# Latent attention of a transformer tower: row maxima from one pass of scores, transposed probabilities from a second

**Profiler page.** One profiled execution on the slowest core, in us unless ns is written; L12 is line 12 of the kernel. 1 busy time (PEld: TensorE's weight loads), 2 busy tenths in 40 slices (PEclk: granted clock), 3 DMA queues, 4 the chain that ended last, 5 costly groups with the idle time before them and its releaser, 6 DMA issues. The chain is left out here.

```text
span 5084.1 us, 101063 instructions
## 1 busy us (share of the span) xinstructions
PE 4659.6 (92%) x31792; PEld 3261.0 (64%) x31792; DVE 3348.4 (66%) x6096; ACT 2729.3 (54%) x7318; POOL 1831.5 (36%) x1348
## 2 busy tenths in 40 slices
PE   4789999779999999999999999999999868884999
PEld 2467777546666666666666666666666646663666
DVE  4466666567777777777777777777777556665222
ACT  1233333257776677677767776676676533332222
POOL 1000000055555555555555555555555223332000
PEclk9899999889999999999999999999999978986999
DMA  0000000131112111211121112111211020000000
GB/s 17 0 14 12 12 12 12 40 112 32 32 32 88 32 36 34 86 34 34 32 88 32 32 32 88 32 32 33 64 34 34 23 98 13 12 8 20 4 6 6
DMA packets 139151, 177.82 MB, mean 35 GB/s; under 512 B 27047, under 2 KB 116762, under 8 KB 137180
## 3 DMA queue, kind: packets, MB, share of 16 engines
q1 hardware_dynamic: 138332, 176.68, 12.3%
q0 software_dynamic: 768, 0.53, 0.0%
HBM read 99.01 MB, written 20.99 MB: 24 GB/s over the span
## 5 line engine op out<-in xcount | busy, mean ns | idle before, releaser
L1117 PE MATMUL lt_a<-lt_wqkv,lt_xsT 128*128 (+1 forms) x2304 | 1106.2, 603 | 2.6 <-ACT lt_xsT L1330 2.6
L1620 POOL TENSOR_TENSOR lt_turn_s<-lt_raw,lt_rot_s 128x512 f32<-128x512 f32 x384 | 661.6, 1744 | 1046.9 <-DVE lt_ss L1460 1046.9
L1117 PEld LDWEIGHTS lt_a<-lt_wqkv,lt_xsT 128*128 128x128 f32 x2304 | 401.4, 191 | 312.0 <-issue 296.3
L1368 ACT ACTIVATE lt_sm<-lt_sm,lt_minus_max 128x128 f32<-128x128 f32 x1536 | 594.1, 396 | 1.1
L1625 POOL TENSOR_TENSOR lt_rn<-lt_ss,lt_minus_half 128x16 f32<-128x16 f32 x192 | 560.6, 2920 | 0.0
L1117 PE MATMUL lt_o<-lt_w,lt_yT 128*128 128x341 f32 x1536 | 482.8, 458 | 14.7 <-ACT lt_yT L1389 14.7
L1338 ACT ACTIVATE lt_raw<-lt_a 128x512 f32<-128x512 f32 x384 | 228.3, 594 | 444.2 <-PE lt_a L1117 441.5
L1458 DVE TENSOR_REDUCE lt_ss<-lt_turn_s 128x16 f32<-128x1024 f32 x192 | 233.4, 1216 | 305.9 <-issue 165.2
L621 ACT ACTIVATE ma_probs<-ma_s,ma_bias 128x128 f32<-128x128 f32 (+7 forms) x256 | 189.9, 742 | 413.3 <-DVE ma_bias L568 413.3
L1117 PEld LDWEIGHTS lt_o<-lt_w,lt_yT 128*128 128x128 f32 x1536 | 288.0, 193 | 177.9 <-issue 48.8
L508 PE MATMUL ma_s<-kT_all,ma_qz 128*128 (+3 forms) x768 | 326.0, 536 | 38.0 <-ACT ma_probs L621 28.9
(11 more groups left out here) (256 smaller groups left out, 9445.7 us busy)
## 6 DMA issues: line engine op xcount, KB each, us to landing
lt_v_back<-lt_v SPq DMA_DIRECT2D x192, 256.0 KB, 2.9
lt_wqkv<-in_ffn_wqkv SPq DMA_DIRECT2D x6, 3072.0 KB, 14.4
lt_xs<-tower_rows SPq DMA_DIRECT2D x192, 64.0 KB, 1.8
lt_x<-tower_rows SPq DMA_DIRECT2D x96, 128.0 KB, 2.0
tower_rows<-lt_out_tile SPq DMA_DIRECT2D x96, 128.0 KB, 1.7
ma_qz<-qT_all SPq DMA_DIRECT2D x64, 128.0 KB, 2.2
lt_w<-in_ffn_w SPq DMA_DIRECT2D x6, 1364.0 KB
lt_trig<-in_trig SPq DMA_DIRECT2D x48, 128.0 KB, 2.1
```

Source lines behind the costliest of these rows:

```text
L1117: return nc.tensor.matmul(out, lhsT, rhs, start=start, stop=stop)
L1368: last = nc.scalar.activation(tile, tile, ACT.Exp, bias=minus_max[b][:, r, e, i:i + 1], accum_out=total[:, r, e, i:i + 1])
L1620: last = nc.gpsimd.tensor_tensor(turn_s[:, half, :, first:first + H2], raw[b][:, half, :, other:other + H2], rot_s[:, half, first:first + ...
```

**Timings so far.**

| what | value |
|---|---|
| time, median of 3 runs | 5085.06 us (5081.99 to 5087.28) |
| the profiled execution | 5085.85 us, span 5084.1 us |
| PE busy over the span | 4659.6 us (92%) |
| DVE busy | 3348.4 us (66%) |
| ACT busy | 2729.3 us (54%) |
| POOL busy | 1831.5 us (36%) |
| first and last start of a score matmul of the attention | 270.5 us, 954.8 us |

**Reference program.**

```python
q = jnp.concatenate([q_content, q_rope], axis=-1)
k = jnp.concatenate([k_content, k_rope], axis=-1)
scale = 1.0 / jnp.sqrt(jnp.float32(q.shape[-1]))
scores = jnp.einsum('bhqd,bhkd->bhqk', q, k) * scale
causal = jnp.tril(jnp.ones((Tx, Tx), dtype=bool))
scores = jnp.where(causal[None, None], scores, jnp.float32(-jnp.inf))
attn = jax.nn.softmax(scores, axis=-1)
out = jnp.einsum('bhqk,bhkd->bhqd', attn, v)
```

**Modification.** The attention works with two passes over the scores. The first makes them with queries on the partitions, as before, in chunks of up to 512 keys; VectorE adds the causal block and takes negated row maxima into a column of `minus_max` (tiles of more than 512 keys have two halves, joined at the end of the pair). TensorE transposes that tile, ScalarE copies it to `max_rows`, and 16 small DMAs write its rows into row 48 of each head's transposed queries; row 48 of the transposed keys holds ones. The second pass makes the scores with keys on the partitions, now with the maximum subtracted; ScalarE takes the exponent into `pT`, GpSimd zeroes what lies above the diagonal, and TensorE multiplies with the values stationary, the 4 combinations of head and half of the queries at 4 strips of 32 output partitions. At the end of a pair the output is copied, transposed back and divided. A head's operands take 64 partitions now, not a zero-padded 128, with three banks for each pass, and the loop over pairs is unrolled. The old functions of `mla_attend`, go; the diff shows what replaces them.

```diff
@@ -171,7 +171,10 @@
             nc.vector.memset(minus_half[:, :], -0.5)
             nc.vector.memset(v_all[:, :, :, :], 1.0)
             for b in range(NB):
-                nc.vector.memset(packed[b][:, :, :, :], 0.0)
+                nc.vector.memset(packed[b][:, 0, :, :], 0.0)
+                nc.vector.memset(packed[b][:, 1, :, 0:CONT + ROPE], 0.0)
+                nc.vector.memset(packed[b][:, 1, :, CONT + ROPE:CONT + ROPE + 1], 1.0)
+                nc.vector.memset(packed[b][:, 1, :, CONT + ROPE + 1:SLOT], 0.0)
...
+    CHUNK = 512
+    PER = CHUNK // P
+    MAX_ROW = 48
+    LANES = 3
+    S_CHUNKS = [(qt, c) for qt in range(TILES) for c in range(qt // PER + 1)]
+    T_CHUNKS = [(kt, c) for kt in range(TILES) for c in range(kt // PER, TILES // PER)]
+    N = len(S_CHUNKS)
+    assert len(T_CHUNKS) == N and TILES == 2 * PER
+    LAST_OF = [max(n for n in range(N) if T_CHUNKS[n][0] == kt) for kt in range(TILES)]
+    LAG = N + 6
+    STEPS = ITERS * N
...
+        minus_max = [sb(f"minus_max{j}", [P, P]) for j in range(2)]
+        first_half = [sb(f"first_half{j}", [P, 2, PER]) for j in range(2)]
+        max_rows = [sb(f"max_rows{j}", [2 * TILES, P]) for j in range(2)]
+        pT = [[[sb(f"pT{e}{c}{j}", [P, CHUNK]) for j in range(2)] for c in range(2)] for e in range(2)]
+        oT = sb("oT", [P, CHUNK])
+        rec = sb("rec", [P, PER, 4])
+        s_bank = [pb(f"s{j}") for j in range(LANES)]
+        t_bank = [pb(f"t{j}") for j in range(LANES)]
+        o_bank = pb("o")
+        turn_bank = pb("turn")
...
+        def seen(n):
+            qt, c = S_CHUNKS[n]
+            return c * CHUNK, min((qt + 1) * P - c * CHUNK, CHUNK)
+        def asking(n):
+            kt, c = T_CHUNKS[n]
+            first = max(kt * P, c * CHUNK)
+            return first, (c + 1) * CHUNK - first
+        def own_blocks_up_to(i):
+            return (i // N) * TILES + sum(own_block(n) for n in range(i % N + 1))
+        def steps(seen_step, asking_step, key_tile_done, maxima_done, pair_done):
+            for i in range(STEPS + LAG + N):
+                if i < STEPS:
+                    seen_step(i // N, i % N)
+                a = i - 2
+                if 0 <= a < STEPS and a % N == N - 1:
+                    maxima_done(a // N)
+                t = i - LAG
+                if 0 <= t < STEPS:
+                    asking_step(t // N, t % N)
+                k = t - 2
+                if 0 <= k < STEPS and k % N in LAST_OF:
+                    key_tile_done(k // N, LAST_OF.index(k % N))
+                d = t - 4
+                if 0 <= d < STEPS and d % N == N - 1:
+                    pair_done(d // N)
...
+            for it in range(ITERS):
+                sp.wait_ge(max_copied, it + 1)
+                for e in range(2):
+                    row = 64 * e + MAX_ROW
+                    for qt in range(TILES):
+                        sp.dma_start(qT_all[row:row + 1, it, qt * P:(qt + 1) * P],
+                                     max_rows[it % 2][e * TILES + qt:e * TILES + qt + 1, :]).then_inc(max_in, 16)
...
+            def scores(it, n):
+                i = it * N + n
+                qt, _ = S_CHUNKS[n]
+                first, width = seen(n)
+                for e in range(2):
+                    h, rows = 2 * i + e, slice(64 * e, 64 * e + 64)
+                    if h >= LANES:
+                        pe.wait_ge(s_drained, h - LANES + 1)
+                    nc.tensor.matmul(s_bank[h % LANES][:, 0:width], qT_all[rows, it, qt * P:(qt + 1) * P],
+                                     kT_all[rows, it, first:first + width], start=True, stop=True).then_inc(s_full[e], 1)
+            def turn_maxima(it):
+                pe.wait_ge(halves_joined, it + 1)
+                if it >= 1:
+                    pe.wait_ge(max_copied, it)
+                if it >= 2:
+                    pe.wait_ge(o_kept, 2 * (it - 1))
+                nc.tensor.transpose(turn_bank[:, 0:P], minus_max[it % 2][:, :], ident[:, :]).then_inc(max_turned, 1)
+            def scores_T(it, n):
+                i = it * N + n
+                kt, _ = T_CHUNKS[n]
+                first, width = asking(n)
+                if n == 0:
+                    pe.wait_ge(max_in, 32 * TILES * (it + 1))
+                for e in range(2):
+                    h, rows = 2 * i + e, slice(64 * e, 64 * e + 64)
+                    if h >= LANES:
+                        pe.wait_ge(exp_done, h - LANES + 1)
+                    nc.tensor.matmul(t_bank[h % LANES][:, 0:width], kT_all[rows, it, kt * P:(kt + 1) * P],
+                                     qT_all[rows, it, first:first + width], start=True, stop=True).then_inc(t_full[e], 1)
+            def weigh(it, kt):
+                k = it * TILES + kt
+                pe.wait_ge(exp_done, 2 * (it * N + LAST_OF[kt] + 1))
+                pe.wait_ge(selected, 2 * (k + 1))
+                if kt == 0 and it:
+                    pe.wait_ge(oT_copied, it)
+                for c in range(kt // PER, 2):
+                    at = max(kt * P - c * CHUNK, 0)
+                    for e in range(2):
+                        strip = 32 * (2 * c + e)
+                        last = nc.tensor.matmul(o_bank[strip:strip + VD, at:CHUNK],
+                                                v_all[:, it, kt, e * VD:(e + 1) * VD], pT[e][c][k % 2][:, at:CHUNK],
+                                                start=kt == 0, stop=kt == PER * (c + 1) - 1)
+                last.then_inc(weighed, 1)
+            def turn_o(it):
+                pe.wait_ge(oT_copied, it + 1)
+                pe.wait_ge(max_copied, min(it + 2, ITERS))
+                if it:
+                    pe.wait_ge(o_kept, 2 * it)
+                for a in range(PER):
+                    last = nc.tensor.transpose(turn_bank[:, a * P:(a + 1) * P], oT[:, a * P:(a + 1) * P], ident[:, :])
+                last.then_inc(o_turned, 1)
+            steps(scores, scores_T, weigh, turn_maxima, turn_o)
...
+            def largest(it, n):
+                i = it * N + n
+                qt, c = S_CHUNKS[n]
+                _, width = seen(n)
+                if n == 0 and it >= 2:
+                    dve.wait_ge(max_turned, it - 1)
+                for e in range(2):
+                    own = s_bank[(2 * i + e) % LANES][:, width - P:width]
+                    dve.wait_ge(s_full[e], i + 1)
+                    if own_block(n):
+                        nc.vector.tensor_tensor(own, own, causal[:, :], ALU.add).then_inc(masked, 1)
+                for e in range(2):
+                    if own_block(n):
+                        dve.wait_ge(masked, 2 * own_blocks_up_to(i) - 1 + e)
+                    to = minus_max[it % 2][:, e * TILES + qt:e * TILES + qt + 1] if own_block(n) else \
+                        first_half[it % 2][:, e, qt - PER:qt - PER + 1]
+                    nc.vector.reduce_max(to, s_bank[(2 * i + e) % LANES][:, 0:width], AX, negate=True)\
+                        .then_inc(s_drained, 1)
+                if n == N - 1:
+                    late = minus_max[it % 2][:, 0:2 * TILES].rearrange("p (e q) -> p e q", e=2)[:, :, PER:TILES]
+                    dve.wait_ge(s_drained, 2 * (i + 1))
+                    nc.vector.tensor_tensor(late, late, first_half[it % 2][:, :, :], ALU.min).then_inc(halves_joined, 1)
+            def keep_o(it):
+                got = turn_bank[:, :].rearrange("p (a s d) -> p a s d", a=PER, s=4)
+                dve.wait_ge(o_turned, it + 1)
+                nc.vector.reciprocal(rec[:, :, :].unsqueeze(3), got[:, :, :, CONT:VD]).then_inc(rec_ready, 1)
+                dve.wait_ge(rec_ready, it + 1)
+                for c in range(2):
+                    tiles = slice((it // 8) * TILES + PER * c, (it // 8) * TILES + PER * (c + 1))
+                    cols = slice((it % 8) * 2 * CONT, (it % 8 + 1) * 2 * CONT)
+                    nc.vector.tensor_tensor(o_all[:, tiles, cols].rearrange("p a (e d) -> p a e d", e=2),
+                                            got[:, :, 2 * c:2 * c + 2, 0:CONT],
+                                            rec[:, :, 2 * c:2 * c + 2].unsqueeze(3).to_broadcast([P, PER, 2, CONT]),
+                                            ALU.mult).then_inc(o_kept, 1)
...
+            def exponent(it, n):
+                i = it * N + n
+                kt, c = T_CHUNKS[n]
+                k = it * TILES + kt
+                first, width = asking(n)
+                if k >= 2:
+                    act.wait_ge(weighed, k - 1)
+                for e in range(2):
+                    act.wait_ge(t_full[e], i + 1)
+                    nc.scalar.activation(pT[e][c][k % 2][:, first - c * CHUNK:CHUNK],
+                                         t_bank[(2 * i + e) % LANES][:, 0:width], ACT.Exp, scale=SCALE)\
+                        .then_inc(exp_done, 1)
+            def copy_maxima(it):
+                act.wait_ge(max_turned, it + 1)
+                if it >= 2:
+                    act.wait_ge(max_in, 32 * TILES * (it - 1))
```

(152 more changed lines are left out.)

**Effect.** New time over old: 0.9611, so faster.

| what | before | after |
|---|---|---|
| time, median of 4 runs | 5083.52 us | 4884.48 us (4883.58 to 4886.27) |
| ratio, 95% interval | | 0.9611 [0.9595, 0.9626] |
| the profiled execution's span | 5084.1 us | 4883.1 us |
| attention, first score matmul to last output | 270.5 to 961.2 us, 691 us | 268.6 to 759.0 us, 490 us |

The kernel is 199 us faster: the forecast was 4830 us, inside a range of 4755 to 4940 us. All of it lies in the attention. The stretch behind it is as long as it was, to about 1 us: from the last output to the end are 4122.9 us before and 4124.1 us after. The first row is the kernel before from the end of its attention to the end, the second the same length counted back from the end of the changed kernel, with the same 27024 matmul records in it (columns: stretch, length, busy time and instructions of PE, PEld, DVE, ACT and POOL, granted clock, DMA share, GB/s).

A forecast was written before the change was run, and what follows sets the result against it. TensorE was taken to set the attention's pace: 192 steps of 1.9 to 2.1 us plus 22 of filling and draining make 430 us, 260 less than 690, so 5085 - 260 = 4825 us; predicted 4830 us, range 4755 to 4940.

The forecast's parts named there:

- TensorE sets the pace of the attention: Attention stage before the change: TensorE busy 95 of 100 us, with VectorE's and ScalarE's work below it.
- Fp32 tiles in separate parts of the array run side by side: Attention matmuls: head pairs in 64-row halves and values in 32-column strips overlap, so each pass costs half.
- the tower's 64-row matmuls: Evidence for overlap: the tower's 64*64 matmuls take 213 us for 6144 records, 35 ns each, mean record 276 ns.
- three passes of 326 us: Changed attention on TensorE: two score passes and the streamed probabilities, 978 us one after the other.
- the best case: Changed attention's three passes on TensorE at half cost each: at best near 350 us.
- 490 us less gaps: Changed attention: three passes at half cost, about 490 us less the gaps now in the 326 us.
- A step: Changed attention: one of 192 steps, expected to take 1.9 to 2.1 us.
- The 22 steps of filling and draining: Changed attention: 22 steps added to the 192, for 430 us in all.
- three score banks that let no engine run full: Changed attention: three score banks for two heads keep every engine below full, so 1.9 to 2.1 us a step.
- VectorE was to need 305 us: Attention: 194 us of maxima, 75 us of masks and 128 more reductions of at most 0.29 us, about 305 us.
- The one-row stores between the passes: Changed attention: sixteen one-row stores for each pair, between the passes, may add a wait; no size given.
- The way to a slower kernel: Attention: if strips do not overlap, three serial passes and waits make 800 us of 690, 5195 us; slower: chance 0.06.

The follow-up runs named there:

- the short maxima: Kernel without the first pass's causal addition, with VectorE also taking maxima of only 128 columns of each score chunk: 4867.1 us.

**Why the prediction was right, and which term was too small.**

**The main cause.** The new dataflow has more to stream through TensorE than the old: two passes of scores and one of probabilities, 9216 columns each for a pair of heads. It is faster because parts of the array work side by side: the two heads of a pair in two halves of 64 rows, the four combinations of head and query half in four strips of 32 output columns. With both heads put in the same rows and all weighing in one strip, the kernel took 5231.5 us, 147 us more than before the change; with both side by side it takes 4884.5 us. The 347 us between are the side-by-side work, and at the full clock a pair takes 49.8 us without it, 28.0 us with it, and took 43.2 us before. One of the two is enough for a gain: with the row halves kept and all weighing in one strip the kernel took 5026.7 us, 57 us less than before (37.2 us a pair). With the four strips kept and both heads in the same rows it took 5150.8 us, 67 us more than before, but it had the lower clock up to about 495 us, 185 us longer than the changed kernel; at the full clock its pairs took 40.0 us, also less than 43.2.

Not tried is the old dataflow with its single pass of scores in two row halves. Two such passes are worth 12.0 us a pair here, so by an estimate one would be worth 6.0 us, some 96 us of the 199. How much of the gain needs the new dataflow stays open.

**TensorE sets the pace of the attention, and only the attention moves.** Right. It was busy 287 of 300 us there before and is busy 296 of 300 us now, and the stretch behind the attention lasts 4123 us before and 4124 us after. The stage fell from 691 to 490 us. That TensorE set the pace before was read from its busy share and not tried.

**Fp32 tiles in separate parts of the array run side by side.** The prediction took this from the tower's 64-row matmuls, whose 6144 records of 276 ns mean filled only 213 us. The comparison is weaker than it looks, for records overlap without any side-by-side work too: the old kernel's 1152 full-array transposes of 273 ns mean filled 168 us, 146 ns each. What does speak for it is that 35 ns a record is far less than the 107 ns that 128 columns take at the pace of the changed kernel with both heads in the same rows and one strip, where four records of 512 columns took 1.71 us. The claim itself is right: four score records of 512 columns take 0.96 us in two row halves and 1.71 us in one; eight weighing records take 0.98 us in four strips and 3.54 us in one. The prediction halved three passes of 326 us and called 350 us the best case, a figure that its own terms (490 us less gaps) don't lead to. The streams of the changed kernel do add up to 21.9 us a pair, 350 us in all, but from other terms: 7.7 us for each pass of scores, half of 15.4 and not of 20.4, and 5.6 us for the weighing, whose four strips save more than half. That the two agree is luck.

**A step was to take 1.9 to 2.1 us, the stage 430 us.** This term was too small. A step took 2.33 us (28.0 us a pair), so the 192 steps took 448 us where 2.0 us each had made 384. The 22 steps of filling and draining were well sized, 42 us against 44. The stage took 490 us, 60 us more than forecast, and the kernel gained 199 us and not 255. The reason given for the margin above the streams, three score banks that let no engine run full, holds for a part. With VectorE's causal addition left out the kernel took 4880.2 us, not told apart from 4884.5; with reductions of 128 columns instead of up to 512 as well it took 4867.1 us, and with exponents cut in the same way too 4861.0 us. The first two together shortened a pair by 0.9 us and all three by 1.5 us, of the 6.1 us above the streams. In the changed kernel the second head started one record late 4.1 times a pair because its score bank was not free, and with the short maxima never. The rest lies in TensorE's own sequence of short groups, which the prediction had no term for: in the kernel with the addition, the reductions and the exponents all cut, the groups took 4.0 us a pair beyond their streams at the changes between first pass, second pass and weighing, 0.12 to 0.21 us each, and 0.6 us before the transpose of the maxima. Some of that is still waits, and why a change takes that long stays open.

**VectorE was to need 305 us.** Too much: it was busy 264 us. The 384 reductions in smaller pieces cost 195 us where 256 had cost 194. It did not matter, as VectorE is not the limit.

**The one-row stores between the passes may add a wait.** TensorE's matmuls sat idle for them 5.0 us in the stage and its weight loads 14.9 us, at most 1.2 us a pair if the two are added. That was read from the trace and not tried by itself.

**The way to a slower kernel was 5195 us, with three serial passes and a stage of 800 us.** With neither halves nor strips side by side the kernel took 5231.5 us and the stage 840 us, so the mechanism was well judged: the change would have lost. The size is in part luck, as three passes of 326 us, the prediction's own price, would make 978 us. The condition it named, strips that do not overlap, is not enough: with the weighing alone in one strip the kernel took 5026.7 us and was still faster than before.

**What to carry to other kernels.**

Count the columns that each dataflow streams and then ask which of its matmuls leave rows or columns of the array free for others. A reordering that streams more columns can still win (a stage of 691 us became one of 490) if its operands fall into separate row halves and output strips, and here lost without both. A weight load that waits for another engine is no proof that the engine holds TensorE up: here TensorE's loads of the first pass waited 93 us for VectorE, its matmuls sat idle 8 us for it, and leaving out the causal addition, 53 us of VectorE's work, changed the time by less than the noise. But idle time is no proof of the contrary where matmuls run side by side, for the engine is busy too when one half of its rows stands still: shorten the other engine's work and see. Here reductions of 128 columns on top brought 13 us more.

**What the runs showed of the hardware.**

**A change from one kind of matmul to another takes time.** The weighing groups (128 rows, strips of 17 columns) that a group of scores (two halves of 64 rows) follows took 0.12 us beyond their streams, alike in the changed kernel and in those with VectorE's and ScalarE's work cut. A second-pass group followed by a first-pass group, both in the same row halves, took less than 0.01 us beyond them (means of 10 to 12 pairs).

**The granted clock does not follow TensorE's busy share alone.** With both heads in the same 64 rows and the weighing still in four strips, TensorE was busy 99 and 100 of 100 us from 300 to 500 us and was granted 0.50 and 0.51 of full speed, 1.2 GHz; from 500 us on it had 1.00, 2.4 GHz, at the same busy share. It had come out of a stretch, 250 to 300 us, in which only the first pass ran and the clock was 0.63. With the weighing in one strip too, the clock was 0.78 from 300 to 400 us and 1.00 after that. The changed kernel had these rows (stretch, length, busy time and records of PE, PEld, DVE, ACT and POOL, granted clock, DMA share, GB/s) and 1.00 from 350 to 700 us:

```profile
250.00:300.00 50.00, 36.79 (x101) 17.68 (x100) 26.47 (x67) 4.42 (x13) 0.00 (x0) 0.65 0.01 3
300.00:350.00 50.00, 48.36 (x217) 22.17 (x219) 28.77 (x74) 16.56 (x37) 6.07 (x22) 0.87 0.01 1
```

So this stage opened at the lower clock in every kernel of the new dataflow, and that is where the kernel with both heads in the same rows is thought to have lost the 74 us that its pairs at the full clock do not explain. That kernel ran once, and what made its clock rise at about 495 us was not found.
